# Shorter scale chains, idle TensorE products and a split first tile at the end of a quantized feed-forward

**Profile.** One profiled execution on the slowest core, in us unless ns is written; L12 is line 12 of the kernel. 1 busy time (PEld: TensorE's weight loads), 2 busy tenths in 40 slices (PEclk: granted clock), 3 DMA queues, 4 the chain that ended last, 5 costly groups with the idle time before them and its releaser, 6 DMA issues.

```text
span 422.5 us, 8445 instructions
## 1 busy us (share of the span) xinstructions
PE 323.3 (77%) x3273; PEld 267.9 (63%) x3273; DVE 293.3 (69%) x559; ACT 241.9 (57%) x374; POOL 124.8 (30%) x193
## 2 busy tenths in 40 slices
PE   7799846878979999996719999999995000069997
PEld 6487645456868878885518888867884000058886
DVE  6589988785684675665987343349999999943331
ACT  1465746975566666667677333359974597033330
POOL 7403620873763697736302700000000000000000
PEclk9899969898999999999968999999999555569999
DMA  9991144181454344300000000000000000001111
GB/s 180 372 363 74 42 149 135 20 190 27 87 107 98 74 101 89 77 4 2 0 1 2 2 0 0 0 0 0 0 0 1 0 0 0 1 12 51 50 51 50
DMA packets 21478, 25.45 MB, mean 60 GB/s; under 512 B 9105, under 2 KB 18322, under 8 KB 21410
## 3 DMA queue, kind: packets, MB, share of 16 engines
q1 hardware_dynamic: 17698, 24.32, 21.3%
q10 hardware_dynamic: 3712, 0.60, 1.1%
q0 software_dynamic: 32, 0.03, 0.0%
HBM read 12.59 MB, written 4.46 MB: 40 GB/s over the span
## 4 chain that ended last, share of the span: by engine, by line
PE 42%; DVE 41%; ACT 7%; issue 6%; POOL 2%; DMA 2%; ACTq 1%; POOLq 0%; DVEq 0%
PE ps L1702 11%; PE ps L1676 11%; PE ps L1521 5%; PE ps L1509 4%; DVE arena L1322 4%; DVE mxs L1323 4%; DVE arena L1281 4%; DVE mxs L1285 3%; DVE arena L1133 3%; DVE negm L1127 3%; DVE st L969 2%; PE ps L1399 2%; DVE mxs L1290 2%; POOL arena L529 2%; DMA b1c<-in_L_tok_b 2%
## 5 line engine op out<-in xcount | busy, mean ns | idle before, releaser
L1676 PE MATMUL ps<-arena 128*128 (+1 forms) x384 | 89.1, 393 | 0.8 <-ACT arena L824 0.8
L1676 PEld LDWEIGHTS ps<-arena 128*128 128x128 f32 x384 | 72.5, 190 | 17.0 <-ACT arena L824 2.0
L824 ACT ACTIVATE arena<-ps 128x544 f32 (+1 forms) x48 | 29.7, 624 | 34.5 <-PE ps L1676 34.5
L1702 PE MATMUL ps<-arena 128*128 128x256 f32 x204 | 46.3, 391 | 2.8 <-ACT arena L871 2.8
L1127 DVE TENSOR_REDUCE negm<-ps 128x8 f32<-128x544 f32 x32 | 23.0, 718 | 33.7 <-PE ps L1498 33.7
L1702 PEld LDWEIGHTS ps<-arena 128*128 128x128 f32 x204 | 40.1, 197 | 8.9 <-ACT arena L871 3.1
L714 ACT ACTIVATE arena<-arena,sc 128x544 f32<-128x544 f32 x32 | 24.0, 748 | 33.8 <-DVE arena L1133 33.8
L1509 PE MATMUL ps<-ident,arena 128*68 128x128 f32 x256 | 34.2, 278 | 7.3 <-ACT arena L721 7.3
L1361 PE MATMUL ps<-ident,sc 128*128 128x128 f32 x7 | 2.6, 370 | 47.1 <-DVE sc L1325 32.9
L871 ACT ACTIVATE arena<-arena,sc 128x768 f32<-128x768 f32 x17 | 15.6, 932 | 39.2 <-DVE arena L1332 39.2
L1521 PEld LDWEIGHTS ps<-arena 128*64 128x64 f32 x1024 | 32.5, 138 | 6.6 <-issue 6.6
(11 more groups left out here) (219 smaller groups left out, 678.3 us busy)
## 6 DMA issues: line engine op xcount, KB each, us to landing
arena<-arena SPq DMA_DIRECT2D x64, 136.0 KB, 2.9
arena<-in_x SPq DMA_DIRECT2D x3, 768.0 KB, 11.3
h<-token_scratch SPq DMA_DIRECT2D x1, 2176.0 KB, 9.5
out<-h SPq DMA_DIRECT2D x17, 128.0 KB, 1.7
arena<-in_txt SPq DMA_DIRECT2D x1, 1024.0 KB, 11.5
token_scratch<-in_txt SPq DMA_DIRECT2D x1, 1024.0 KB, 9.8
arena<-in_L_tok_W_mlp SPq DMA_DIRECT2D x3, 256.0 KB, 6.3
arena<-in_L_attn_Wqkv SPq DMA_DIRECT2D x1, 768.0 KB, 9.5
```

The lines of the kernel that those rows point to most:

```text
L824: act.activation(dst[:, 2 * m:2 * m + 2, bass.ds(GT * n, GT)], ps[:, 2 * m:2 * m + 2, 0:GT], ACT.Copy).then_inc(sem(f"{which}_out"), 1)
L1676: ins = mm(ps[:, 2 * m + a, 0:GT], w[:, c, P * (2 * m + a):P * (2 * m + a + 1)], x2T[:, c, bass.ds(GT * n, GT)], start=c == 0, stop=c == D ...
L1702: ins = mm(ps[:, t % 4, 0:D], up[:, c, P * t:P * (t + 1)], downT[:, c, :], start=c == 0, stop=c == MC - 1)
```

**Starting point.**

| Quantity | Value |
|---|---|
| Time, median of 3 runs | 424.81 us (423.94 to 425.58) |
| Profiled execution, time | 424.28 us |
| Profiled execution, span | 422.5 us |
| Mean granted TensorE clock | 0.906 |
| Busy TensorE matmul / VectorE / ScalarE | 323.3 / 293.3 / 241.9 us |
| Last product (L1702), busy TensorE | 46.3 us |

**Task.**

```python
def act_qdq(x):
    qmax = 2.0 ** 15 - 1.0
    scale = jnp.maximum(jnp.max(jnp.abs(x)) / qmax, 1e-12)
    return jnp.clip(jnp.round(x / scale), -qmax - 1.0, qmax) * scale
...
x = act_qdq(x)
up = act_qdq(x @ lpbq_dequant(w_up).T)
gate = act_qdq(x @ lpbq_dequant(w_gate).T)
sig = fixed_qdq_u16(jax.nn.sigmoid(gate))
gate = act_qdq(gate * sig)
o = act_qdq(gate * up)
return o @ lpbq_dequant(w_down).T
```

**Patch.**

`rescale` loses two of its four instructions. The smallest scale is now applied to the maximum in integer units (`least_x2`, `least_g`, `least_p`, computed ahead), so that a maximum, a multiplication and a reciprocal give the factor for rounding; the true scale (`sg`, `su`, `shh`, `soo`) is computed by a multiplication behind it. TensorE gets 20 bf16 products of the identity into bank 5, which nothing reads, once VectorE's last elementwise product is done, and 20 more behind the transposition of the last maximum. The first tile of the last product is rounded in two halves of three blocks each, and TensorE waits for each half separately.

```diff
--- before.py
+++ after.py
@@ -197,7 +197,7 @@
         names = ("sqkv", "iqkv", "sproj", "iproj", "sx", "ix", "f", "if2", "sq", "sk", "sv", "so", "io",
                  "sh", "ix2", "sx2", "sg", "rg", "su", "ru", "shh", "rh", "soo", "ro", "t0", "t1", "t2",
                  "sop", "bmx", "am0", "am1", "am2", "am3", "am4", "am5", "am6", "am7", "amu",
-                 "magic", "nmagic", "one", "spare", "tok_eps", "ln_eps")
+                 "least_x2", "least_g", "least_p", "magic", "nmagic", "one", "spare", "tok_eps", "ln_eps")
         assert len(names) <= 64
         C = {n: sc[:, k:k + 1] for k, n in enumerate(names)}
 
@@ -865,9 +865,12 @@
                 act.activation(g, g, ACT.Identity, bias=C["magic"], scale=C["rh"]).then_inc(sem("hid_y"), 1)
                 if n + 3 < NBG:
                     up_y(n + 3)
+            act.wait_ge(sem("prod_y"), 1)
+            u = up[:, 0:3, 0:P]
+            act.activation(u, u, ACT.Identity, bias=C["nmagic"]).then_inc(sem("prod_int"), 1)
             for t in range(NT):
-                act.wait_ge(sem("prod_y"), t + 1)
-                u = up[:, :, P * t:P * (t + 1)]
+                act.wait_ge(sem("prod_y"), t + 2)
+                u = up[:, 0 if t else 3:MC, P * t:P * (t + 1)]
                 act.activation(u, u, ACT.Identity, bias=C["nmagic"]).then_inc(sem("prod_int"), 1)
 
 
@@ -1246,6 +1249,8 @@
                                 -MAGIC, None, ALU.add).then_inc(sem("x2T"), 1)
 
 
+            chain(V.tensor_scalar(C["least_x2"], C["ix2"], 32767.0 * 1e-12, None, ALU.mult))
+
             def part_max(which, src, n, m):
                 dve.wait_ge(sem(f"{which}_out"), 3 * n + m + 1)
                 dve.wait_ge(sem("x2_max"), 1)
@@ -1260,17 +1265,17 @@
             V.tensor_reduce(C["am5"], mxs[:, 0:24], axis=AX.X, op=ALU.max).then_inc(sem("gate_max"), 1)
             spread_max("am5", 6)
 
-            def rescale(mx, unit_scale, s, r):
-
-                chain(V.tensor_scalar(C["t0"], C[mx], unit_scale, 1.0 / 32767.0, ALU.mult, ALU.mult))
-                chain(V.tensor_scalar(C[s], C["t0"], 1e-12, None, ALU.max))
-                chain(V.reciprocal(C["t1"], C[s]))
-                return V.tensor_tensor(C[r], C["t1"], unit_scale, ALU.mult)
-
-            rescale("am5", C["sx2"], "sg", "rg").then_inc(sem("rg"), 1)
+            def rescale(mx, least, r):
+
+                chain(V.tensor_scalar(C["t0"], C[mx], least, 1.0 / 32767.0, ALU.max, ALU.mult))
+                return V.reciprocal(C[r], C["t0"])
+
+            rescale("am5", C["least_x2"], "rg").then_inc(sem("rg"), 1)
             dve.wait_ge(sem("rg"), 1)
+            chain(V.tensor_tensor(C["sg"], C["t0"], C["sx2"], ALU.mult))
             g = group(gate, 0)
             V.tensor_scalar(g, g, C["rg"], MAGIC, ALU.mult, ALU.add).then_inc(sem("gate_y0"), 1)
+            chain(V.tensor_tensor(C["least_g"], C["rg"], C["least_x2"], ALU.mult))
 
             def hidden(n):
 
@@ -1302,16 +1307,20 @@
             V.tensor_reduce(C["amu"], mxs[:, 0:NBG], axis=AX.X, op=ALU.max).then_inc(sem("u_max"), 1)
             hidden_max(NBG - 2)
             spread_max("amu", 7)
-            rescale("amu", C["sx2"], "su", "ru").then_inc(sem("ru"), 1)
+            rescale("amu", C["least_x2"], "ru").then_inc(sem("ru"), 1)
+            chain(V.tensor_tensor(C["su"], C["t0"], C["sx2"], ALU.mult))
             hidden(NBG - 1)
             hidden_max(NBG - 1)
             V.tensor_reduce(C["am6"], mxs[:, 32:32 + NBG], axis=AX.X, op=ALU.max).then_inc(sem("h_max"), 1)
             spread_max("am6", 6)
-            rescale("am6", C["sg"], "shh", "rh").then_inc(sem("rh"), 1)
+            rescale("am6", C["least_g"], "rh").then_inc(sem("rh"), 1)
             dve.wait_ge(sem("rh"), 1)
             g = group(gate, 0)
             V.tensor_scalar(g, g, C["rh"], MAGIC, ALU.mult, ALU.add).then_inc(sem("hid_y0"), 1)
+            chain(V.tensor_tensor(C["shh"], C["t0"], C["sg"], ALU.mult))
             chain(V.tensor_tensor(C["t2"], C["shh"], C["su"], ALU.mult))
+            chain(V.reciprocal(C["t1"], C["t2"]))
+            chain(V.tensor_scalar(C["least_p"], C["t1"], 32767.0 * 1e-12, None, ALU.mult))
             for n in range(NBG):
                 u = group(up, n)
                 dve.wait_ge(sem("up_y"), n + 1)
@@ -1319,17 +1328,25 @@
                     dve.wait_ge(sem("hid_y"), n)
                 else:
                     dve.wait_ge(sem("hid_y0"), 1)
-                chain(V.scalar_tensor_tensor(u, u, MAGIC, ints(n), ALU.subtract, ALU.mult))
+                V.scalar_tensor_tensor(u, u, MAGIC, ints(n), ALU.subtract, ALU.mult).then_inc(
+                    sem("prod_last" if n == NBG - 1 else "prod"), 1)
+                if n < NBG - 1:
+                    dve.wait_ge(sem("prod"), n + 1)
+                else:
+                    dve.wait_ge(sem("prod_last"), 1)
                 chain(V.tensor_reduce(mxs[:, 48 + n:49 + n], u, axis=AX.XY, op=ALU.max,
                                       apply_absolute_value=True))
             V.tensor_reduce(C["am7"], mxs[:, 48:48 + NBG], axis=AX.X, op=ALU.max).then_inc(sem("p_max"), 1)
             spread_max("am7", 6)
-            rescale("am7", C["t2"], "soo", "ro").then_inc(sem("ro"), 1)
+            rescale("am7", C["least_p"], "ro").then_inc(sem("ro"), 1)
             dve.wait_ge(sem("ro"), 1)
 
             def prod_y(t):
-                u = up[:, :, P * t:P * (t + 1)]
-                V.tensor_scalar(u, u, C["ro"], MAGIC, ALU.mult, ALU.add).then_inc(sem("prod_y"), 1)
+                for a, b in ((0, 3), (3, MC)) if t == 0 else ((0, MC),):
+                    u = up[:, a:b, P * t:P * (t + 1)]
+                    V.tensor_scalar(u, u, C["ro"], MAGIC, ALU.mult, ALU.add).then_inc(sem("prod_y"), 1)
+                if t == 0:
+                    chain(V.tensor_tensor(C["soo"], C["t0"], C["t2"], ALU.mult))
 
             def final(t):
                 dve.wait_ge(sem("down_mm"), t + 1)
@@ -1350,10 +1367,10 @@
 
             pe.wait_ge(sem("ident"), 1)
 
-            def dummies(n):
+            def dummies(n, bank=6):
 
                 for _ in range(n):
-                    mm(ps[:, 6, 0:P], ident16[:, :], ident16[:, :], start=True, stop=True)
+                    mm(ps[:, bank, 0:P], ident16[:, :], ident16[:, :], start=True, stop=True)
 
             def turn_max(key, ready, bank):
 
@@ -1693,12 +1710,17 @@
             turn_max("amu", "u_max", 7)
             pe.wait_ge(sem("ffnwT"), 9)
             turn_max("am6", "h_max", 6)
+            pe.wait_ge(sem("prod_last"), 1)
+            dummies(20, 5)
             turn_max("am7", "p_max", 6)
+            dummies(20, 5)
             for t in range(NT):
-                pe.wait_ge(sem("prod_int"), t + 1)
+                pe.wait_ge(sem("prod_int"), t + 2 if t else 1)
                 if t >= 4:
                     pe.wait_ge(sem("final"), t - 3)
                 for c in range(MC):
+                    if t == 0 and c == 3:
+                        pe.wait_ge(sem("prod_int"), 2)
                     ins = mm(ps[:, t % 4, 0:D], up[:, c, P * t:P * (t + 1)], downT[:, c, :], start=c == 0,
                              stop=c == MC - 1)
                 ins.then_inc(sem("down_mm"), 1)
```

**Forecast.** The feed-forward's end was taken as a single chain, VectorE, scale, rounding, then TensorE's last product, so savings there shorten the span: 0.76 + 0.56 + 2.3 - 0.1 = 3.5 us, from 424.8 to 421.3 us, range 420.5 to 423.2.

**Effect.** Run time went down by 0.77%.

The changed kernel takes 421.47 us (median of 17 runs), the kernel before 424.68 us in the same comparison: a ratio of 0.9923, 95% interval 0.9907 to 0.9939. The profiled execution of the changed kernel took 421.07 us, with a span of 419.2 us.

The account below looks back on a forecast made before the run.

Parts of the forecast that it names:

- Scale chains: Feed-forward scales: two fewer small instructions save 0.38 us at gate, hidden and product, 0.19 at up; less 0.57, together 0.76 us.
- The setup for the last limit: Behind the hidden scale, three more small instructions stand ahead of the first elementwise product: plus 0.57 us.
- Split first tile: Before the last product: rounding its first tile in halves could save 0.78 us; with a fixed part per instruction, 0.56 taken.
- Clock: Last product: it starts at half clock, losing about 2.3 us; idle products begun about 4.3 us ahead give 2.3 back.
- A second stretch at half clock inside the last product: Strongest way to slower: clock rises in the idle products, falls again inside the last product; 425.9 us, slower at 0.03.
- Hold by idle products: Before the last product: a transposition or a first matmul held behind the idle products costs 0.1 us.
- The gap between the two bursts: Between the idle products: if it keeps the clock low until the last product, only 1.2 us remain: 423.6 us.

**Why the prediction was nearly right.**

The measured 421.47 us lie beside the 421.3 us that were predicted, and the main cause is the one that was named: the granted TensorE clock. The three gains measure 3.18 us together (0.73, 0.46 and 1.99) where 3.62 were expected (0.76, 0.56 and 2.3), each of them less, and the 0.1 us taken off for a hold was not needed. The runs of the changed kernel scatter from 420.91 to 424.07 us, so it is in part luck that the median came within 0.2 us.

Before, the last product began after TensorE had been idle for 32.9 us, run one transposition and waited again; its clock was at 0.50 (1.2 GHz) and rose to 1.00 (2.4 GHz) 4.1 us later. With 40 idle products ahead of it, 20 on each side of the transposition of the last maximum, the clock is at 1.00 when it begins, and its busy time falls from 46.30 to 44.31 us. That is 1.99 of the 3.18 us that the feed-forward gained from the gate maximum on. The idle products alone, added to the kernel before, gave 1.98 us of that stretch (a time ratio of 0.9945, 0.9911 to 0.9978), and without them the changed kernel took 0.9974 (0.9947 to 1.0002) of the time before: its shorter chains and split tile gained 1.51 us in the profile, which the times alone do not tell from nothing. The Trainium skill, "TensorE: Matmul & The Clock Gate", section "The HAM clock gate (the 'warmup' mystery)", gives the gate two states, 1.2 and 2.4 GHz; the traces here agree, with 0.50 and 1.00, and values such as 0.71 only in the stretch in which the clock changes.

Point by point:

- **Scale chains: 0.76 us expected, 0.73 measured.** Two small instructions fewer ahead of a scale save 0.38 us, as the price of 0.19 us for each such instruction said: the gate scale came 0.38 us earlier, the hidden scale 0.39, the product scale 0.38. The up scale, with one instruction fewer, gave 0.20 of an expected 0.19. The setup for the last limit, three new instructions between the hidden scale and the first elementwise product, cost 0.56 us of an expected 0.57. About 0.07 us of the gate scale's lead were lost before the first hidden group (0.40 us where ScalarE starts to round the gate, 0.33 where VectorE starts on that group). So of all the scales ahead of it only 0.35 us reach the last maximum, and the product scale's 0.38 come on top.
- **Split first tile: 0.56 us expected, 0.46 measured.** This term was too large. A half takes more than half: VectorE's 128x384 rounding took 0.50 us on the chain where 128x768 took 0.63, ScalarE's 0.62 where the whole took 0.94. As an estimate from these pairs, the fixed part of such an instruction is near 0.3 to 0.4 us (twice the half less the whole). The Trainium skill, "VectorE: DVE Perf Modes", in its section on the TRN2 errata, says that operations of VectorE and ScalarE that read SBUF pay a fixed extra latency for each instruction. The pairs fit that; how much of the fixed part is this latency no run here shows.
- **Clock: 2.3 us expected, less 0.1 for a hold; 1.99 measured.** This step was mis-sized. The loss was read as the first result's 4.93 us after the rounding less the 2.59 us between results. But the first result also has a way through the start of the product that no clock gives back: at full clock it still took 2.94 us, and so did the whole first tile of the kernel before with the idle products alone. The difference of like with like, 4.93 less 2.94, is 1.99 us, and half of the 4.1 us at half clock says the same (2.0). A second stretch at half clock inside the last product, which was named as the way to a slower kernel, did not come: the clock stayed at 1.00 to the product's end.
- **Hold by idle products: 0.1 us expected, none measured.** From the first reduction of the last maximum to the second it took 0.73 us with the idle products and without, and the first matmul followed 1.96 us after the second in both. Only with the first burst taken away, where the second ran at half clock to its end, did the first matmul come 0.13 us later (2.09).
- **The gap between the two bursts** was named as the risk. None shows in the changed kernel: TensorE is busy without a break from 368 to 371 us. The first burst began 4.55 us ahead of the last product (4.3 expected), it ended just as the transposition could start, and the second went on to 371.8 us. That the first burst's length fits VectorE's last maximum was not worked out ahead, so here luck had a part. The clock rose 3.2 us after the first idle product, and the 0.5 us without work behind the second burst did not lower it. With the second burst taken away the first ended at half clock, the gap to the product was 2.0 us, and the product was as slow as without any idle products (45.99 and 45.98 us). With the first burst taken away the clock rose 1.5 us into the product, which took 44.99 us.

The chain of waits on the page misleads in one place: it runs through the first burst for 2.31 us, as if the transposition waited for it. VectorE's last reduction ends at 369.77 us (369.61 + 0.16) and the transposition starts at 369.86; taking the burst away, alone or with the other, moved it by nothing (0.73 us from that reduction to the next in all three kernels).

**What to carry to other kernels.**

Where a dense stretch of matmuls follows a long wait of TensorE, look at the granted clock in windows of 1 us. Where TensorE sets the pace of the stretch, as here, half of the time that it spends at half clock is a fair measure of what raising the clock early can give back (2.0 of 4.1 us). Look too at whether the clock rises before the idle products end. A burst that ended at half clock and left a gap of 2.0 us was worth nothing here, and one that began 2.1 us ahead and ran into the stretch gave 1.0 of the 1.7 us that both bursts gave. Once the clock had risen, the products did not need to reach the stretch: in the kernel before with the idle products alone TensorE idled for 1.3 us ahead of the last product, the clock stayed at 1.00, and the product took the same 44.31 us.

A scale that gates a stage should have only what rounding needs ahead of it, but the work moved behind it must not land ahead of the next thing on the same engine: three instructions put there took back 0.56 us where the two that were saved at that scale gave 0.39.

**What was not expected of the hardware.**

With only the 20 idle products ahead of the transposition, TensorE worked for 2.6 us, idled for 2.0 us, and its clock then rose 3.4 us after the next work began, no earlier than without the first 2.6 us (3.4 us too). And the time from the start of the last product to the rise differed between two kernels with no idle products, 4.1 us in the kernel before and 3.4 us in the changed one, which moved the end by 0.33 us. Each of these is one profiled execution, so the runs do not show whether the kernel or the execution sets it.
